# Counts and tile list formed one iteration earlier, ahead of the last shared products

### What is the reference?

```python
h = xf @ shared_w1 + shared_b1
t = swiglu5(h, shared_act[0], ..., shared_act[4])
z = t @ shared_w2 + shared_b2
gate_probs = softmax(xf @ gate_w + gate_b, -1)
w, idx = top_k(gate_probs, 2)
w = w / sum(w, axis=-1, keepdims=True)
cw = sum(one_hot(idx, 16) * w[..., None], axis=1)
he = einsum('nd,edh->enh', xf, expert_w1) + expert_b1[:, None, :]
te = swiglu5(he, expert_act ...)
oe = einsum('enh,ehd->end', te, expert_w2) + expert_b2[:, None, :]
y = einsum('ne,end->nd', cw, oe)
return (y + z).reshape(shape)
```

### What does the change do?

The count of the tokens and the list of tiles are put into the iteration of the last chunk's slots (iteration 21, lag 6), at the end of TensorE's and of VectorE's list; the transposes, products and addition of z of the last chunk are in iteration 22, after it. VectorE's constant copies into `teT` stay behind the pipeline. ScalarE clears the part of the table that is for the bias columns in iteration 20, at the end of its list, instead of after the pipeline. SyncE writes 9 strips of zeros instead of 8 and ScalarE 7 instead of 8. TensorE waits for the last addition of z before the expert loop.

```diff
--- before.py
+++ after.py
@@ -462,7 +462,7 @@
             sp.wait_ge(zeros_ready, 1)
             sp.dma_start(xs_d[DUMMY:DUMMY + 128, :], zeros).then_inc(tails, 16)
             sp.wait_ge(tail_at, 1)
-            for e in range(0, E, 2):
+            for e in range(9):
                 c = sp.value_load(cnt1.bitcast(I32)[0:1, e:e + 1], min_val=0, max_val=E * REGION)
                 sp.dma_start(xs_d[bass.ds(c, 128), :], zeros).then_inc(tails, 16)
             sp.wait_ge(map_ready, 1)
@@ -722,9 +722,15 @@
                 after(act, z_ps, n)
                 act.activation(tT[0:IH, :], bank(0)[0:IH, :], ACT.Copy).then_inc(tt_sb, 1)
 
+            def table_clear(n, s):
+                if not (isinstance(n, int) and n == CHUNKS - 1):
+                    return
+                act.wait_ge(wo_ps, CHUNKS)
+                act.activation(table3[:, :, TB1:], zeros[:, 0:IH].unsqueeze(1).to_broadcast([128, E, IH]), ACT.Copy).then_inc(table_cleared, 1)
+
             act.wait_ge(params_ready, 1)
             act.wait_ge(rel_steps, 5)
-            staged(act, CHUNKS, [(copy_first, 1), (q_copy, 0), (tt_copy, 7), (weight_exp, 6), (at_copy, 4), (copy_second, 1), (norm_ffn, 5), (swish_tanh, 6), (v_copy, 3), (xft_copy, 5), (twin, 5), (k_copy, 0), (exps, 2)], 4, CHUNKS)
+            staged(act, CHUNKS, [(copy_first, 1), (q_copy, 0), (tt_copy, 7), (weight_exp, 6), (at_copy, 4), (copy_second, 1), (norm_ffn, 5), (swish_tanh, 6), (v_copy, 3), (xft_copy, 5), (twin, 5), (k_copy, 0), (exps, 2), (table_clear, 5)], 4, CHUNKS)
 
             def fetch(n, s):
                 i = rowe.bitcast(I32)
@@ -746,10 +752,8 @@
                     act.wait_ge(ye_out[s], (n - s) * 2)
                 act.activation(ye[s], bank(6 + s % 2)[:, 0:D], ACT.Copy).then_inc(ye_ready, 1)
 
-            act.wait_ge(wo_ps, CHUNKS)
-            act.activation(table3[:, :, TB1:], zeros[:, 0:IH].unsqueeze(1).to_broadcast([128, E, IH]), ACT.Copy).then_inc(table_cleared, 1)
             act.wait_ge(tail_at, 1)
-            for e in range(1, E, 2):
+            for e in range(9, E):
                 c = act.value_load(cnt1.bitcast(I32)[0:1, e:e + 1], min_val=0, max_val=E * REGION)
                 act.dma_start(xs_d[bass.ds(c, 128), :], zeros).then_inc(tails, 16)
             act.wait_ge(map_ready, 1)
@@ -950,19 +954,23 @@
             pe.wait_ge(params_ready, 1)
             pe.wait_ge(b1sh_in, 16)
             pe.wait_ge(rel_steps, 5)
-            staged(pe, CHUNKS, [(q_proj, 0), (ac_first, 1), (turn_t, 7), (pv_first, 4), (pv_second, 4), (ranks, 6), (ac_second, 1), (z_products, 7), (v_proj, 3), (wo, 4), (xft, 5), (k_proj, 0), (first_products, 5)], 4, CHUNKS)
-
-
-            pe.wait_ge(seen_ready, CHUNKS)
-            pe.matmul(bank(4)[:, 0:E], onesb, seen[CHUNKS % 2], start=True, stop=True)
-            pe.matmul(bank(4)[0:E, 32:33], seen[CHUNKS % 2], onesb[:, 0:1], start=True, stop=True).then_inc(counts_ps, 1)
-            pe.wait_ge(prep, 3)
-            pe.matmul(bank(4)[0:E, 64:65], w("tri16")[0:E], cnt[0:E, 2:3], start=True, stop=True).then_inc(prep_mm, 1)
-            pe.wait_ge(prep, 5)
-            pe.matmul(bank(4)[0:1, 128:128 + ETILES], ones1[0:E, 0:1], cmp[0:E], start=True, stop=True)
-            pe.matmul(bank(1)[0:1, 0:ETILES], cnt[0:E, 2:3], cmp[0:E], start=True, stop=True).then_inc(prep_mm, 1)
+            def tile_map(n, s):
+                if not (isinstance(n, int) and n == CHUNKS - 1):
+                    return
+                pe.wait_ge(seen_ready, CHUNKS)
+                pe.matmul(bank(4)[:, 0:E], onesb, seen[CHUNKS % 2], start=True, stop=True)
+                pe.matmul(bank(4)[0:E, 32:33], seen[CHUNKS % 2], onesb[:, 0:1], start=True, stop=True).then_inc(counts_ps, 1)
+                pe.wait_ge(prep, 3)
+                pe.matmul(bank(4)[0:E, 64:65], w("tri16")[0:E], cnt[0:E, 2:3], start=True, stop=True).then_inc(prep_mm, 1)
+                pe.wait_ge(prep, 5)
+                pe.matmul(bank(4)[0:1, 128:128 + ETILES], ones1[0:E, 0:1], cmp[0:E], start=True, stop=True)
+                pe.matmul(bank(1)[0:1, 0:ETILES], cnt[0:E, 2:3], cmp[0:E], start=True, stop=True).then_inc(prep_mm, 1)
+
+            staged(pe, CHUNKS, [(q_proj, 0), (ac_first, 1), (turn_t, 7), (pv_first, 4), (pv_second, 4), (ranks, 6), (ac_second, 1), (z_products, 7), (v_proj, 3), (wo, 4), (xft, 5), (k_proj, 0), (first_products, 5), (tile_map, 6)], 4, CHUNKS)
+
 
             pe.wait_ge(map_ready, 1)
+            pe.wait_ge(z_added, CHUNKS)
 
             def xet(n, s):
                 pe.wait_ge(xe_in[s], landed(n, s, RING))
@@ -1268,43 +1276,46 @@
                 dve.wait_ge(z_ps, n + 1)
                 dve.tensor_tensor(cols(wnT, n), bank(0), cols(wnT, n), ALU.add).then_inc(z_added, 1)
 
-            staged(dve, CHUNKS, [(best_two, 6), (norm_scale, 5), (one_hots, 6), (sum_exps, 3), (add_scores, 2), (row_max, 2), (slots_of, 6), (clip_gate, 6), (clip_up, 6), (add_z, 7), (probabilities, 3), (add_h1, 4), (seen_so_far, 6), (h1_stats, 4), (weights_of, 6), (swiglu_b, 6), (turn_p, 3)], 4, CHUNKS)
-
-
-            dve.wait_ge(counts_ps, 1)
-
-            dve.tensor_tensor(cnt1[0:1, 0:E].bitcast(I32), bank(4)[0:1, 0:E], r("ebase")[0:1], ALU.add).then_inc(tail_at, 1)
-            dve.memset(ones1, 1.0)
+            def tile_map(n, s):
+                if not (isinstance(n, int) and n == CHUNKS - 1):
+                    return
+                dve.wait_ge(counts_ps, 1)
+
+                dve.tensor_tensor(cnt1[0:1, 0:E].bitcast(I32), bank(4)[0:1, 0:E], r("ebase")[0:1], ALU.add).then_inc(tail_at, 1)
+                dve.memset(ones1, 1.0)
+
+                ci = cnt.bitcast(I32)
+                dve.tensor_scalar(ci[0:E, 0:1], bank(4)[0:E, 32:33], 127.0, None, ALU.add).then_inc(prep, 1)
+                dve.wait_ge(prep, 1)
+                dve.tensor_scalar(ci[0:E, 1:2], ci[0:E, 0:1], 7, None, ALU.arith_shift_right).then_inc(prep, 1)
+                dve.wait_ge(prep, 2)
+                dve.tensor_copy(cnt[0:E, 2:3], ci[0:E, 1:2]).then_inc(prep, 1)
+                dve.wait_ge(prep, 3)
+                dve.wait_ge(prep_mm, 1)
+                dve.tensor_copy(cnt[0:E, 3:4], bank(4)[0:E, 64:65]).then_inc(prep, 1)
+                dve.wait_ge(prep, 4)
+
+                dve.tensor_scalar(cmp[0:E], w("iota")[0:E], cnt[0:E, 3:4], None, ALU.is_ge).then_inc(prep, 1)
+                dve.wait_ge(prep_mm, 2)
+                ex, first, use, tmp = (rowf[0:1, k * ETILES:(k + 1) * ETILES] for k in range(4))
+                dve.tensor_copy(ex, bank(4)[0:1, 128:128 + ETILES])
+                dve.tensor_tensor(first, w("iota")[0:1], bank(1)[0:1, 0:ETILES], ALU.subtract).then_inc(prep, 1)
+                dve.wait_ge(prep, 6)
+                dve.tensor_scalar(use, ex, float(E), None, ALU.is_lt)
+                dve.tensor_scalar(tmp, ex, float(REGION), -float(DUMMY), ALU.mult, ALU.add).then_inc(prep, 1)
+                dve.wait_ge(prep, 7)
+                dve.scalar_tensor_tensor(tmp, first, 128.0, tmp, ALU.mult, ALU.add).then_inc(prep, 1)
+                dve.wait_ge(prep, 8)
+                dve.tensor_tensor(tmp, tmp, use, ALU.mult)
+                dve.scalar_tensor_tensor(rowe[0:1].bitcast(I32), ex, float(TW), use, ALU.mult, ALU.mult).then_inc(prep, 1)
+                dve.wait_ge(prep, 9)
+                dve.tensor_scalar(rowi[0:1].bitcast(I32), tmp, float(DUMMY), None, ALU.add).then_inc(map_ready, 1)
+
+            staged(dve, CHUNKS, [(best_two, 6), (norm_scale, 5), (one_hots, 6), (sum_exps, 3), (add_scores, 2), (row_max, 2), (slots_of, 6), (clip_gate, 6), (clip_up, 6), (add_z, 7), (probabilities, 3), (add_h1, 4), (seen_so_far, 6), (h1_stats, 4), (weights_of, 6), (swiglu_b, 6), (turn_p, 3), (tile_map, 6)], 4, CHUNKS)
+
+
             for t in teT:
                 dve.tensor_copy(t[IH:], ident[IH:, IH:IH + 1].to_broadcast([128 - IH, 128]))
-
-            ci = cnt.bitcast(I32)
-            dve.tensor_scalar(ci[0:E, 0:1], bank(4)[0:E, 32:33], 127.0, None, ALU.add).then_inc(prep, 1)
-            dve.wait_ge(prep, 1)
-            dve.tensor_scalar(ci[0:E, 1:2], ci[0:E, 0:1], 7, None, ALU.arith_shift_right).then_inc(prep, 1)
-            dve.wait_ge(prep, 2)
-            dve.tensor_copy(cnt[0:E, 2:3], ci[0:E, 1:2]).then_inc(prep, 1)
-            dve.wait_ge(prep, 3)
-            dve.wait_ge(prep_mm, 1)
-            dve.tensor_copy(cnt[0:E, 3:4], bank(4)[0:E, 64:65]).then_inc(prep, 1)
-            dve.wait_ge(prep, 4)
-
-            dve.tensor_scalar(cmp[0:E], w("iota")[0:E], cnt[0:E, 3:4], None, ALU.is_ge).then_inc(prep, 1)
-            dve.wait_ge(prep_mm, 2)
-            ex, first, use, tmp = (rowf[0:1, k * ETILES:(k + 1) * ETILES] for k in range(4))
-            dve.tensor_copy(ex, bank(4)[0:1, 128:128 + ETILES])
-            dve.tensor_tensor(first, w("iota")[0:1], bank(1)[0:1, 0:ETILES], ALU.subtract).then_inc(prep, 1)
-            dve.wait_ge(prep, 6)
-            dve.tensor_scalar(use, ex, float(E), None, ALU.is_lt)
```

(9 more changed lines are left out.)

### What does the profiler show before the change?

One profiled execution on the slowest core, in us unless ns is written; L12 is line 12 of the kernel. 1 busy time (PEld: TensorE's weight loads), 2 busy tenths in 40 slices (PEclk: granted clock), 3 DMA queues, 4 the chain that ended last, 5 costly groups with the idle time before them and its releaser, 6 DMA issues.

```text
span 687.0 us, 21205 instructions
## 1 busy us (share of the span) xinstructions
PE 489.6 (71%) x6370; PEld 368.1 (54%) x6370; DVE 550.3 (80%) x1995; ACT 422.9 (62%) x1133; POOL 408.3 (59%) x457
## 2 busy tenths in 40 slices
PE   4877574987979989898888533778787878688000
PEld 3665232665756767676777422656565656566000
DVE  2999205579989999989998663999999999788386
ACT  3588553475747657556445314878887787777353
POOL 3699502226866666676667750666666666567454
PEclk9999695699999999989768755999999999989555
DMA  4133221333333333333311632333333333232697
GB/s 127 49 105 106 64 91 69 101 102 105 108 114 108 115 114 112 110 102 116 125 49 49 195 92 52 93 95 92 92 92 89 89 91 92 81 86 64 185 333 235
DMA packets 90725, 73.62 MB, mean 107 GB/s; under 512 B 9631, under 2 KB 77727, under 8 KB 90527
## 3 DMA queue, kind: packets, MB, share of 16 engines
q1 hardware_dynamic: 71135, 49.50, 25.0%
q0 software_dynamic: 8832, 17.93, 7.7%
q10 hardware_dynamic: 10688, 5.25, 2.7%
HBM read 36.57 MB, written 36.07 MB: 106 GB/s over the span
## 4 chain that ended last, share of the span: by engine, by line
DVE 46%; PE 16%; issue 14%; DMA 12%; POOL 4%; ACT 3%; DVEq 2%; SPq 2%; ACTq 0%; POOLq 0%
DVE bdt L1326 7%; DMA BD<-bd_d 4%; DVE bdt L1317 4%; DVE bdt L1330 3%; DVE SS L1132 3%; PE ps L853 2%; DVE bdt L1323 2%; DVE small L1138 2%; DMA bdt<-ys_d 2%; DVE QVP L1154 2%; DVE W L1239 2%; DMA bd_d<-bdt 2%; PE ps L880 2%; DVE bdt L1325 2%; DVE small L1142 1%
## 5 line engine op out<-in xcount | busy, mean ns | idle before, releaser
L579 POOL DMA_INDIRECT ys_d<-bdt x144 | 139.3, 967 | 93.6 <-issue 48.5
L562 POOL DMA_INDIRECT xs_d<-bdt,small x128 | 129.4, 1011 | 38.6 <-issue 33.3
L733 ACT ACTIVATE bdt<-QVP 128x424 f32 x144 | 80.2, 557 | 47.5 <-issue 45.0
L550 POOL TENSOR_TENSOR SS<-SS,small 128x512 f32<-128x512 f32 x32 | 36.2, 1149 | 93.3 <-DVE small L1138 93.3
L977 PE MATMUL ps<-bdt 128*128 128x192 f32 x288 | 76.9, 350 | 0.0
L981 PE MATMUL ps<-W,bdt 128*96 128x128 f32 x144 | 45.6, 317 | 42.3 <-DVE bdt L1333 39.8
L642 ACT ACTIVATE bdt<-ps 128x512 f32<-128x512 f32 x64 | 34.7, 594 | 47.2 <-PE ps L853 47.2
L1132 DVE TENSOR_TENSOR SS<-bdt,BD 128x1024 f32<-128x1024 f32 x16 | 30.8, 1928 | 40.4 <-DMA BD<-bd_d 40.4
L986 PE MATMUL ps<-bdt 128*128 128x128 f32 x288 | 58.2, 284 | 0.1
L737 ACT ACTIVATE bdt<-bdt 128x96 f32<-128x96 f32 x144 | 51.8, 360 | 9.5 <-DVE bdt L1325 9.4
L981 PEld LDWEIGHTS ps<-W,bdt 128*96 128x96 f32 x144 | 18.1, 125 | 68.9 <-DVE bdt L1333 68.2
(11 more groups left out here) (212 smaller groups left out, 1382.9 us busy)
## 6 DMA issues: line engine op xcount, KB each, us to landing
bdt<-xs_d SPq DMA_DIRECT2D x144, 64.5 KB
bd_d<-bdt SPq DMA_DIRECT2D x16, 528.0 KB, 3.0
BD<-bd_d SPq DMA_DIRECT2D x32, 256.0 KB
bdt<-ys_d SPq DMA_DIRECT2D x32, 256.0 KB, 4.0
res_d<-bdt SPq DMA_DIRECT2D x32, 128.0 KB, 2.2
res<-res_d SPq DMA_DIRECT2D x16, 256.0 KB, 8.8
out<-bdt ACTq DMA_DIRECT2D x16, 256.0 KB, 4.1
ys_d<-bdt POOLq DMA_INDIRECT x144, 2.3
```

The costliest lines, as they stand in the source:

```text
L562: pool.indirect_dma_start(out=xs_d, out_offset=bass.IndirectOffsetOnAxis(ap=sl32[s].bitcast(I32)[:, k * TILES + t:k * TILES + t + 1], axis=0),
L579: pool.indirect_dma_start(out=ys_d, out_offset=bass.IndirectOffsetOnAxis(ap=place[s].bitcast(I32), axis=0), in_=ye[s], in_offset=None).the ...
L733: act.activation(mine[s], table[:, bass.ds(c, TW)], ACT.Copy).then_inc(mine_ready, 1)
```

### How fast was the old version?

| | before |
|---|---|
| median of 3 runs | 680.75 us (679.74 to 682.22) |
| the profiled execution's own time | 688.77 us, span 687.0 us |
| busy share: TensorE matmul / VectorE / ScalarE / GpSimd | 71% / 80% / 62% / 59% |
| list of tiles done (VectorE L1306) | starts at 409.43 us, 0.22 us long |
| last scattered write of GpSimd to `xs_d` (L562) | starts at 406.53 us, 0.96 us long |
| first load of a tile (SyncE L480) | 418.70 us |
| first transpose of the expert loop (TensorE L969) | 420.70 us |

### Faster or slower?

The kernel needs nearly the same time, 0.37% less.

| | before | after |
|---|---|---|
| median | 681.46 us (14 runs, 679.74 to 683.61) | 679.11 us (14 runs, 676.97 to 682.10) |
| ratio | | 0.9963, 95% interval 0.9947 to 0.9980 |
| profiled execution | 688.77 us, span 687.0 | 682.10 us, span 680.3 |

The kernel is 2.35 us faster by the medians; the interval of the ratio allows 1.4 to 3.6 us.

What follows compares the result with a forecast made beforehand. Strips of zeros before the expert loop were taken to bind, not the tile list. Issuing 1.6 us sooner, with landing up to 1 us sooner, started the tiles some 2.3 us earlier: 680.75 - 2.3 = 678.4 us, range 676.7 to 680.6.

Steps and rivals of the forecast that it cites:

- What binds: Passage from chunk loop to expert tiles: strips of zeros, not the tile list, set the pace, 1.0 to 1.1 us each.
- SyncE: SyncE's strips follow the counts, formed 4.5 us earlier: first strip near 401.0 us, ninth near 409.8.
- ScalarE: ScalarE's strips wait behind the late transposes' copy: first near 405.2 us as before, last of seven near 411.6, not 413.2.
- Landing: Last strips of zeros, 4.69 us to land before, meet less traffic once SyncE is silent: up to 1 us sooner.
- 1.6 us of issuing: ScalarE writes seven strips, not eight, so the last is issued near 411.6 us instead of 413.2.
- The way to the other side: Last transposes and z products, pushed back 2.8 us, make ScalarE's seven strips end later: about 682 us; chance of slower 0.06.

### Why was the prediction right, and where it was not?

**Main cause.** The kernel is 2.35 us faster because the strips of zeros behind the experts' rows are issued sooner, as the counts that give their places are there at +0.1 instead of +4.7 us. The first expert tile can't be loaded before the last strip has landed. Counted, like every moment here, from the end of VectorE's last SwiGLU operation, the last strip was issued at +13.5 to +13.6 us before and at +11.1 after, and the first load moved from +17.53 (in a second trace of the kernel before; +18.96 in the first) to +14.94, 2.6 us sooner; behind it the program took 268.3 us after and 268.3 and 268.8 before, so no giving back shows (over all the traces this part took 267.6 to 269.8 us). Two variants show the cause. With the early list of tiles kept and only the strips held back until the last z addition, the load came at +20.11 and the ratio to the kernel before was 1.0040 (1.0015 to 1.0066). With the counts early and the list put back behind the pipeline, the load stayed at +15.04 and the ratio was 0.9966 (0.9930 to 1.0001).

**What binds: right.** The prediction said that the strips and not the list set the start of the expert loop, each strip taking 1.0 to 1.1 us of the engine that issues it. After the change the list is done at +4.7, ten microseconds before the first load; SyncE's nine took 9.27 us. The Trainium skill, "DMA: Bandwidth & Descriptors", section "Issuing engines are not separate DMA queues", says that DMAs started by several engines run on the same 16 DMA engines, and that starting them on more than one saves only the time of starting them, usually small. One start is smaller than its transfer here too, 1.1 us against landings of 1.7 to 4.7 us. But the starts of one engine stand one behind another while the landings overlap, so that the starts of eight or nine short writes to places read from a register, 8 to 9 us of each engine, are the term that counts.

**SyncE: right.** Its first strip was forecast 1.3 us after the last SwiGLU operation and its ninth at +10.1. They were issued at +1.1 and +10.0 (407.1 us in the trace).

**ScalarE: the direction right, the size off.** The forecast let ScalarE begin no sooner than before (+5.5; it was +5.65), as TensorE does the list's products ahead of the last transposes. These did start late, at +2.6 against a forecast of +2.9, and the copy behind them ended at +4.3. The step that failed is the time from that copy to the first strip. The forecast allowed 0.9 us and gave no reason for it; that is what lay in the old trace between the counts (end 404.44) and the strip (405.39), with no copy in between. It is 0.3 us: the copy ended at 401.34 and the first strip was issued at 401.66, since ScalarE had begun to load the strip's place before its copy ended (the row `401.25 0.18 ACTq L757` is already part of that). With the clearing of the bias columns put back ahead of ScalarE's strips, the first strip was even issued 1.04 us before the end of this clearing. The Trainium skill, "Perfetto Trace Analysis", section "DVE / Act Engine Instruction (TENSOR_ADD, Activation, etc)", has the sequencer fetch and decode the next instruction while the engine may still be executing; the trace agrees. So issuing gained 2.4 us (2.3 against the first trace of the kernel before) and not 1.6. Nearly all of the difference is the start of ScalarE's strips: it was forecast 0.2 us sooner than before (+5.5 against +5.65) and came 1.0 us sooner (+4.6).

**Landing: the size about right, from an unusual row.** The forecast started from 4.69 us for the last strip and took up to 1 us off, as SyncE would have fallen silent. After the change it was 2.69 us. But a second trace of the unchanged kernel shows 3.15, and one with the early clearing alone 3.11, so that only about 0.5 us of this can be put down to the change. In the first trace all strips landed slowly, in 4.2 us by the median against 3.2 and 2.9 in those two and 3.1 after the change. That SyncE's silence shortened the landing was not shown: with the list put back behind the pipeline ScalarE was silent for the last 1.3 us, and the last strip took 3.86 us. Term by term: the forecast had 1.6 us of issuing, which leaves 0.7 of landing, 2.3 in all; measured against the second trace are 2.45 us of issuing (+13.58 to +11.13) and 0.46 of landing, less 0.3 us that SyncE took longer from the last landing to the first load (0.80 before, 1.12 after), 2.6 in all. That the sum came so near the 2.35 timed owes something to errors on opposite sides.

**What the forecast left out.** It told of the early clearing of the bias columns nowhere. SyncE waits for this clearing before a load that stands ahead of its strips. With the clearing put back behind ScalarE's pipeline and everything else as changed, SyncE's strips began at +7.4 instead of +1.1, the load came at +19.07, and the ratio was 1.0049 (1.0016 to 1.0082), slower than before. Alone, in the kernel before, the early clearing brought nothing that shows (load at +17.47, ratio 0.9994, 0.9964 to 1.0025). It is not an item of the sum but a gate on it. The split into nine and seven strips was in the sum: 1.07 us of its 1.6 us of issuing is the one strip that ScalarE no longer writes. With eight strips for each engine the last one was issued 1.0 us later, as that says, but the load came only 0.44 us later and the ratio was 0.9969 (0.9945 to 0.9993), which the times can't tell from the full change.

**The way to the other side** was that ScalarE's strips, pushed back by the late transposes, would end later than the eight did. The last of them was issued 2.0 us sooner (+13.2 before, +11.1 after). With the list put back behind the pipeline, and so no push, ScalarE began at +2.1 and SyncE's ninth strip was the last, issued at +10.1; yet the first load did not move (+15.04 against +14.94), because this strip landed in 3.86 us and not in 2.69. Whether the push costs up to 1 us is open.

**The traces.** The profiled executions before and after differ by 6.7 us, 2.7 of them ahead of the end of the last SwiGLU operation, where of the moved work only the clearing, two transfers of SyncE that wait for it and the two products of the counts run. Two traces of one unchanged kernel reach the end of the last SwiGLU operation at 393.10 and 399.74 us. That is the spread of the pipeline in front; a gain of 0.35% is read from the stretch that the change touches, and the length of that stretch, too, wants a second trace (17.53 and 18.96 us).

### What carries over to other kernels?

When a transfer waits for many short writes to places read from registers, look at who issues the last of them and when it may start, not at how early the data for the transfer are known; ending the issuing sooner gave nearly all of the 2.6 us by which the first load moved, and the early list showed no gain. An engine that issues in order is held by the first wait in its list, so follow every wait ahead of the moved work: without the early clearing, which alone showed no gain, the change makes the kernel slower. Count moments from a common event ahead of the change, and take a second trace of the old kernel before explaining a term of one microsecond.

### What did the runs show of the hardware?

- The last of the 64.5 KB strips took from 1.70 to 4.69 us to land. With both engines issuing to the end it was 4.69 and 3.15 us (two traces of one kernel) and 3.11 with the early clearing alone; with the other engine silent for the last 1.1 and 1.3 us, 2.69 and 3.86; for the last 2.7, 3.2 and 5.1 us, 1.84, 2.45 and 1.70. This fits strips in flight holding each other up, but it was not isolated: two traces of one kernel differ by 1.5 us, and by 1.0 us in the median of all their strips (4.2 and 3.2). GpSimd's scattered writes don't explain the longest landing, as the last of them was issued by 407.5 us, 5.7 us ahead of that strip. The Trainium skill, "DMA: Bandwidth & Descriptors", section "Anatomy of one DMA — SWDGE (gpsimd) path", gives about 2.0 us as the fixed cost of one DMA, most of it the receipt of the write. The shortest of these landings, 1.70 and 1.84 us, are a little under it; SyncE and not GpSimd issued them.
- ScalarE issued a transfer while its own earlier operation still ran: strip at 402.97, clearing from 402.54 to 404.01. So program order alone did not order this engine's transfer behind its computing.
